# A mixer's opening as one unrolled loop: turning, projections, convolutions on VectorE, one inversion of all lengths

### Which function is being tuned?

```python
def dwconv_causal(x_cl, w):          # depthwise, 4 taps
    k = w.shape[1]
    xp = jnp.pad(x_cl, ((0, 0), (0, 0), (k - 1, 0)))
    return jax.lax.conv_general_dilated(xp, w[:, None, :], (1,), 'VALID', ...)
...
q = short_conv_silu(hidden_states @ Wq, conv_q_w).reshape(b, L, h, dk)
k = short_conv_silu(hidden_states @ Wk, conv_k_w).reshape(b, L, h, dk)
v = short_conv_silu(hidden_states @ Wv, conv_v_w).reshape(b, L, h, dv)
beta = jax.nn.sigmoid(hidden_states @ Wb)
...
q = l2norm(q)                        # x * rsqrt(sum(x * x, -1) + 1e-06)
k = l2norm(k)
v = v * beta[..., None]
kb = k * beta[..., None]
```

### Which lines change?

The two stages become one, `mixer_inputs`, with all loops unrolled. Per block it normalises and turns x, forms q with four matmuls as before, k and v with one matmul each, and convolves k and v on VectorE, four taps by one multiplication and three fused multiply-adds each. The sigmoid is computed in the loop as 0.5 * (1 + tanh(x / 2)), and the products with beta are made there by GpSimd. The sums of squares of all blocks are gathered in one PSUM tile of 64 partitions x 512; they are inverted and rooted once after the loop, spread back over the channels by 16 matmuls, and multiplied onto q, k and beta * k.

```diff
-def mixer_projections(nc, space, kept, lay, w_qkv, conv_qkv, w_b):
+def mixer_inputs(nc, space, kept, lay, w_qkv, conv_qkv, w_b):
...
+    raw = (lay.delta, lay.ms)
+    def at(n):
+        return n % B, slice(n // B * TB, n // B * TB + TB)
...
+            for n in range(NB):
+                b, cols = at(n)
+                pool.wait_ge(kv_kept, BEGUN + 2 * n + 1)
+                pool.wait_ge(beta_made, BEGUN + n + 1)
+                pool.tensor_tensor(lay.ch[:, 2, b, cols], beta[n % 2][:], lay.ch[:, 1, b, cols], ALU.mult)
+                pool.wait_ge(kv_kept, BEGUN + 2 * n + 2)
+                pool.tensor_tensor(lay.ch[:, 3, b, cols], beta[n % 2][:], v_of(n), ALU.mult).then_inc(kb_made, 1)
+            for n in range(NB):
+                b, cols = at(n)
+                pool.wait_ge(rq_kept, BEGUN + n + 1)
+                pool.tensor_tensor(lay.ch[:, 0, b, cols], lay.ch[:, 0, b, cols], spread_q[n % 2][:], ALU.mult).then_inc(q_scaled, 1)
         @block.tensor
         def _(pe):
+            def turn(n):
+                b, cols = at(n)
+                pe.wait_ge(x_ready, BEGUN + n + 1)
+                pe.wait_ge(x_kept, BEGUN + n)
+                for i in range(NT):
+                    last = pe.transpose(ps_t[:, i, :], kept.z[:, b, n // B * NT + i, :], kept.ident[:])
+                last.then_inc(turned, 1)
+            def lengths(n):
+                pe.wait_ge(sq_made, BEGUN + n + 1)
+                for j in range(2):
+                    m = 2 * n + j
+                    first = MH * (2 * NB - 1 - m)
+                    last = pe.matmul(ps_n[0:2 * NB * MH, :], members[:, first:first + 2 * NB * MH], squares[n % 2][:, j],
+                                     start=m == 0, stop=m == 2 * NB - 1, skip_group_check=True)
+                last.then_inc(n_done, 1)
+            turn(0)
             pe.wait_ge(diag_made, BEGUN + 1)
-            for j in range(3):
-                last = pe.matmul(ps_qkv[:, j, :], kept.ones[:], diag[:, j].rearrange("p k d -> p (k d)"), start=True, stop=True)
-            last.then_inc(row_done, 1)
-            pe.wait_ge(taps_made, BEGUN + 4)
-            pe.wait_ge(made, BEGUN + 4)
-            with pe.Fori(0, NTB) as blk:
-                for b in range(B):
-                    n = B * blk + b
-                    for j in range(3):
-                        pe.wait_ge(silu_done, BEGUN + 3 * n + j)
-                        for k in range(SHORT):
-                            last = pe.matmul(ps_qkv[:, j, :], w_taps[:, j, k, :], lay.x_t[:, b, bass.ds(blk * TB + k, TB)],
-                                             start=k == 0, stop=k == SHORT - 1)
-                        last.then_inc(qkv_done, 1)
-                    pe.wait_ge(b_kept, BEGUN + n)
-                    pe.matmul(ps_b[:], w_beta[:].rearrange("d h k -> d (h k)"), lay.x_t[:, b, bass.ds(blk * TB + SHORT - 1, TB)],
-                              start=True, stop=True).then_inc(b_done, 1)
-                    pe.wait_ge(sq_done, BEGUN + n + 1)
-                    pe.wait_ge(n_kept, BEGUN + n)
-                    for j in range(2):
-                        last = pe.matmul(ps_n[:, j, :], heads[:], squares[b][:, j], start=True, stop=True)
-                    last.then_inc(n_done, 1)
+            pe.matmul(ps_n[:], kept.ones[:], diag[:].rearrange("p k d -> p (k d)"), start=True, stop=True).then_inc(row_done, 1)
+            pe.wait_ge(w_loaded, BEGUN + 16 * 7)
+            for n in range(NB):
+                pe.wait_ge(x_kept, BEGUN + n + 1)
+                pe.wait_ge(raw_kept, BEGUN + 2 * n)
+                pe.matmul(ps_k[:], w[:, K], x_window(n, SHORT - 1), start=True, stop=True).then_inc(k_done, 1)
+                pe.matmul(ps_v[:], w[:, V], x_window(n, SHORT - 1), start=True, stop=True).then_inc(v_done, 1)
+                if n + 1 < NB:
+                    turn(n + 1)
+                if n == 0:
+                    pe.wait_ge(taps_made, BEGUN + 2)
+                    pe.wait_ge(padded, BEGUN + 1)
+                pe.wait_ge(q_kept, BEGUN + max(n - 1, 0))
+                for k in range(SHORT):
+                    last = pe.matmul(ps_q[n % 2][:], w_taps[:, k, :], x_window(n, k), start=k == 0, stop=k == SHORT - 1)
+                last.then_inc(q_done, 1)
+                pe.wait_ge(tanh_done, BEGUN + n)
+                pe.matmul(ps_b[:], w_beta[:].rearrange("d h k -> d (h k)"), x_window(n, SHORT - 1),
+                          start=True, stop=True).then_inc(b_done, 1)
+                if n == 2:
+                    pe.wait_ge(made, BEGUN + 5)
+                if n >= 2:
+                    lengths(n - 2)
+            lengths(NB - 2)
+            lengths(NB - 1)
+            pe.wait_ge(raw_kept, BEGUN + 2 * NB)
+            pe.wait_ge(q_kept, BEGUN + NB)
+            pe.wait_ge(rows_made, BEGUN + 3)
+            pe.wait_ge(root_made, BEGUN + 1)
+            for n in range(NB):
+                for j in (K, Q):
+                    m = 2 * n + (j == Q)
+                    if n >= 2:
+                        pe.wait_ge(rq_kept if j == Q else k_scaled, BEGUN + (n - 1 if j == Q else 2 * (n - 1)))
+                    pe.matmul(ring[m % 4][:], rows_of[:, 2 * n + j].rearrange("p h c -> p (h c)"), inverse[:],
+                              start=True, stop=True).then_inc(r_done, 1)
         @block.scalar
         def _(act):
-            with act.Fori(0, NTB) as blk:
-                for b in range(B):
-                    n = B * blk + b
-                    act.wait_ge(ch_kept, BEGUN + B * blk)
-                    for j in range(3):
-                        act.wait_ge(qkv_done, BEGUN + 3 * n + j + 1)
-                        act.activation(act_out[b][:, j], ps_qkv[:, j], ACT.Silu).then_inc(silu_done, 1)
-                        if j == 1:
-                            act.wait_ge(silu_done, BEGUN + 3 * n + 2)
-                            act.wait_ge(n_done, BEGUN + B * blk)
-                            act.activation(squares[b][:], act_out[b][:, 0:2], ACT.Square).then_inc(sq_done, 1)
-            act.wait_ge(b_kept, BEGUN + NB)
-            act.wait_ge(n_kept, BEGUN + NB)
-            for b in range(B):
-                act.activation(beta[:, b], beta[:, b], ACT.Sigmoid).then_inc(beta_ready, 1)
-            for b in range(B):
-                act.activation(norm_k[:, b], norm_k[:, b], ACT.Sqrt).then_inc(root_ready, 1)
-                act.activation(norm_q[:, b], norm_q[:, b], ACT.Sqrt).then_inc(root_ready, 1)
+            def keep_x(n):
+                act.wait_ge(turned, BEGUN + n + 1)
+                act.activation(x_window(n, SHORT - 1), ps_t[:].rearrange("p i d -> p (i d)"), ACT.Copy).then_inc(x_kept, 1)
+            def activate(n):
+                b, cols = at(n)
+                act.wait_ge(conv_chain, BEGUN + 8 * n + 7)
+                act.activation(lay.ch[:, 1, b, cols], acc[n % 2][:, 0], ACT.Silu).then_inc(kv_kept, 1)
+                act.wait_ge(conv_chain, BEGUN + 8 * n + 8)
+                act.activation(v_of(n), acc[n % 2][:, 1], ACT.Silu).then_inc(kv_kept, 1)
+                act.wait_ge(n_done, BEGUN + max(n - 1, 0))
+                act.wait_ge(q_kept, BEGUN + n + 1)
+                act.wait_ge(kv_kept, BEGUN + 2 * n + 1)
+                act.activation(squares[n % 2][:], lay.ch[:, 0:2, b, cols], ACT.Square).then_inc(sq_made, 1)
+            keep_x(0)
+            for n in range(NB):
+                b, cols = at(n)
+                act.wait_ge(k_done, BEGUN + n + 1)
+                act.activation(raw[0][:, b, cols], ps_k[:], ACT.Copy).then_inc(raw_kept, 1)
+                act.wait_ge(v_done, BEGUN + n + 1)
+                act.activation(raw[1][:, b, cols], ps_v[:], ACT.Copy).then_inc(raw_kept, 1)
+                if n + 1 < NB:
+                    keep_x(n + 1)
+                act.wait_ge(q_done, BEGUN + n + 1)
+                act.activation(lay.ch[:, 0, b, cols], ps_q[n % 2][:], ACT.Silu).then_inc(q_kept, 1)
+                act.wait_ge(b_done, BEGUN + n + 1)
+                act.wait_ge(beta_made, BEGUN + max(n - 1, 0))
+                act.activation(tanh[n % 2][:], ps_b[:], ACT.Tanh, scale=0.5).then_inc(tanh_done, 1)
+                if n >= 1:
+                    activate(n - 1)
+            activate(NB - 1)
+            act.wait_ge(inverted, BEGUN + 1)
+            act.activation(inverse[:], inverse[:], ACT.Sqrt).then_inc(root_made, 1)
+            for n in range(NB):
+                act.wait_ge(r_done, BEGUN + 2 * n + 2)
+                act.wait_ge(q_scaled, BEGUN + max(n - 1, 0))
+                act.activation(spread_q[n % 2][:], ring[(2 * n + 1) % 4][:], ACT.Copy).then_inc(rq_kept, 1)
         @block.vector
         def _(dve):
+            def normalised(n):
+                b, cols = at(n)
+                for i in range(NT):
+                    tile = n // B * NT + i
+                    last = dve.tensor_scalar(kept.z[:, b, tile, :], kept.z[:, b, tile, :], kept.mean_var[:, b, tile, 0:1],
```

(145 more changed lines are left out.)

4 lines of the change are left out of this document (removed).

### What does the profiler show before the change?

How to read it: one execution, slowest core, us unless ns; L and a number is a source line. 1 busy time by engine, 2 the same in 40 slices (tenths; PEclk the granted TensorE clock), 3 DMA queues, 4 the chain that set the end, 5 groups by cost and what they waited for, 6 DMA issues and landing times. The chain is left out here.

```text
span 2869.7 us, 50289 instructions
## 1 busy us (share of the span) xinstructions
PE 2253.8 (79%) x17983; PEld 1183.4 (41%) x17983; DVE 1928.2 (67%) x2612; ACT 924.2 (32%) x1483; POOL 1485.3 (52%) x874
## 2 busy tenths in 40 slices
PE   6518999999999999999989999567818879875282
PEld 5303444444444444444444444343315744354171
DVE  3387888888888888888888788244644567245134
ACT  3303434434443444344334343221221200221151
POOL 1134777777877777788777775410127500021404
PEclk9958999999999999999999999778958989996596
DMA  1100000000000000000000000210032200002212
GB/s 53 39 8 1 1 1 1 2 1 1 2 1 1 12 27 1 1 1 2 1 1 2 1 1 10 82 51 3 0 64 67 48 7 0 9 2 78 67 49 71
DMA packets 105872, 55.33 MB, mean 19 GB/s; under 512 B 49409, under 2 KB 100287, under 8 KB 105663
## 3 DMA queue, kind: packets, MB, share of 16 engines
q1 hardware_dynamic: 103615, 48.26, 6.4%
q0 software_dynamic: 2048, 4.20, 0.5%
HBM read 27.13 MB, written 20.97 MB: 17 GB/s over the span
## 5 line engine op out<-in xcount | busy, mean ns | idle before, releaser
L736 ACT ACTIVATE attention_heads_probs<-attention_heads_ps_s 128x1024 f32<-128x1024 f32 x512 | 524.0, 1024 | 793.3 <-PE attention_heads_ps_s L631 789.4
L787 DVE TENSOR_REDUCE attention_heads_m_parts<-attention_heads_ps_mp 128x2 f32<-128x1024 f32 x512 | 623.9, 1219 | 195.9 <-PE attention_heads_ps_mp L613 194.1
L642 PE MATMUL attention_heads_ps_o<-attention_heads_probs,attention_heads_v 128*64 128x512 f32 x2048 | 504.7, 615 | 0.0
L630 PE MATMUL attention_heads_ps_s<-attention_heads_qhh,attention_heads_khl 128*128 128x512 f32 x1024 | 464.8, 454 | 0.5 <-ACT attention_heads_probs L736 0.5
L631 PE MATMUL attention_heads_ps_s<-attention_heads_qlm,attention_heads_kh 128*128 128x512 f32 x1024 | 411.6, 402 | 0.0
L894 POOL TENSOR_TENSOR attention_heads_sum_p<-attention_heads_sum_p,attention_heads_probs 128x1024 f32<-128x1024 f32 x128 | 355.5, 2777 | 13.0 <-ACT attention_heads_probs L736 1.1
L613 PE MATMUL attention_heads_ps_mp<-attention_heads_khl,attention_heads_qhh 64*128 64x512 f32 x512 | 260.5, 509 | 107.5 <-DVE attention_heads_m_parts L787 104.7
L908 POOL TENSOR_TENSOR attention_heads_pool_tmp<-attention_heads_o_n,keep_o 128x1280 f32<-128x1280 f32 x58 | 137.6, 2372 | 309.9 <-DVE attention_heads_o_n L820 309.9
L613 PEld LDWEIGHTS attention_heads_ps_mp<-attention_heads_khl,attention_heads_qhh 64*128 64x128 f32 x512 | 95.8, 187 | 448.1 <-DVE attention_heads_m_parts L787 347.5
L802 DVE TENSOR_TENSOR attention_heads_sum_d<-attention_heads_sum_d,attention_heads_probs 128x1024 f32<-128x1024 f32 x128 | 279.3, 2182 | 1.6
L613 PE MATMUL attention_heads_ps_mp<-attention_heads_kh,attention_heads_qhh 64*128 64x512 f32 x512 | 260.5, 509 | 0.0
(11 more groups left out here) (353 smaller groups left out, 3172.0 us busy)
## 6 DMA issues: line engine op xcount, KB each, us to landing
zo_dram<-big SPq DMA_DIRECT2D x8, 640.0 KB, 3.3
attention_output_zo_in<-zo_dram SPq DMA_DIRECT2D x16, 320.0 KB, 2.9
attention_heads_qlm<-attention_heads_m_rows SPq DMA_DIRECT2D x256, 0.5 KB
xs_dram<-route_tokens_zeros SPq DMA_DIRECT2D x1, 2560.0 KB
experts_x_in<-xs_dram SPq DMA_DIRECT2D x40, 64.0 KB, 1.8
ys_dram<-experts_y SPq DMA_DIRECT2D x40, 64.0 KB, 1.6
memory_attention_x_in<-L_attn_out_dram SPq DMA_DIRECT2D x16, 128.0 KB, 2.1
x_dram<-attention_inputs_x_n SPq DMA_DIRECT2D x16, 128.0 KB, 1.8
```

The lines of the kernel that those rows point to most:

```text
L630: pe.matmul(ps_s[:, t % 2, a, :], khl[head.s][:, keys], qhh[:, block(qb)], start=True, stop=False)
L642: last = pe.matmul(ps_o[a * DH:(a + 1) * DH, :], v[head.s][:, 2 * j + a, :], probs[:, j, a, :], start=j == 0, stop=j == STEPS - 1)
L736: act.activation(probs[:, j], ps_s[:, t % 2], ACT.Exp).then_inc(exp_done, 1)
L787: dve.tensor_reduce(m_parts[:, q, 2 * half:2 * half + 2], ps_mp[:], AX.X, ALU.max).then_inc(mp_free, 1)
```

### How long did it take before?

| | before |
|---|---|
| median of 3 runs | 2867.92 us (2867.15 to 2876.66) |
| profiled execution, its own time | 2871.4 us |
| its span | 2869.7 us |
| TensorE busy | 2253.8 us (79%) |
| VectorE busy | 1928.2 us (67%) |
| GpSimd busy | 1485.3 us (52%) |
| ScalarE busy | 924.2 us (32%) |
| mean granted clock of TensorE | 0.903 |

### What did the forecast say?

TensorE was taken to bound the loop of projections, in stages with nothing beside them. Opening 6, eight blocks 76 and tail 29 us made 111 us in place of 196: 85 us less, so 2784 us, range 2766 to 2808 us.

### Did it help?

The edit saved 2.5% of the run time.

| | before | after |
|---|---|---|
| median | 2869.39 us (2867.15 to 2876.66, 4 runs) | 2793.99 us (2789.88 to 2805.70, 4 runs) |
| span of the profiled execution | 2869.7 us | 2804.0 us |
| the changed stages, in the trace | 1909.8 to 2105.7: 195.9 us | 1922.6 to 2035.5: 112.9 us |
| all that lies ahead of them | 1909.8 us | 1922.6 us |
| all that lies behind them | 764.0 us | 768.4 us |

The ratio of the times is 0.9747, with a 95% interval of 0.9707 to 0.9788: 75 us less by the medians. The profiled execution of after was the slowest of its four, 2805.7 us, so its span shows 65.7 us less only. Two further executions of the kernel after took 2813.58 and 2791.73 us; they are not in the ratio.

A forecast was written before the change was run, and what follows sets the result against it.

The forecast's parts named there:

- the eight blocks: Loop of projections: eight blocks, each nine matmuls and four transposes on TensorE, were to take 76 us in all.
- TensorE bounds the loop, 48 matmuls less are 45 us less: Loop of projections: TensorE, busy 107.3 of 118.3 us, keeps 48 of 96 matmuls at 0.94 us each; 45 us go.
- VectorE and ScalarE stay just under TensorE: Loop, per block: VectorE about 7.5 us, GpSimd's products adding perhaps one or two, ScalarE about 5.5, TensorE about 9.5.
- a block is about 9.5 us: Loop: nine matmuls and four transposes, the transposes priced at 1.30 us, make about 9.5 us a block against 14.8.
- the reciprocals were hidden except for the last: Loop of the kernel before: 6.55 us in each block, hidden but the last; one half-width reciprocal, about 3.3 us, remains.
- tail 29 us, sixteen spreading matmuls partly at the low clock: After the loop: last block 6 us, addition to root 6 us, spreading matmuls with the last product about 17 us.
- opening 6 us: Ahead of the loop: weights, diagonal and the first block's turning were to take 6 us.
- The end on the other side: Loop: waits leave TensorE at half clock and VectorE's chain adds latency; 26 us a block, 2885 us; chance of slower 0.01.
- The forecast's reading of the old tail: Kernel before, 2070 to 2105.7: TensorE nearly idle, eight to ten microseconds of full-width passes in a row on each engine.
- The feared table loads: Loads between the two activation functions, named without a size as one reason for the upper part of the range.

### Why was the prediction right, and where it was not?

The forecast was 2784 us, 85 us less; measured were 2794 us, 75 us less by the medians, and 83.0 us less in the changed stages themselves. The direction and the mechanism were right. That the sum came so near was luck: three of its terms were off and nearly cancelled, the opening (6 us forecast, 8.9 measured), the eight blocks (76 and 64.8) and the tail (29 and 39.3).

**Main cause of the outcome.** The loop of the mixer's opening was bound by TensorE and stood alone on the path, so matmuls taken from it shortened the kernel one for one. Putting the convolutions of keys and values back on TensorE, alone, made the stage 47.0 us longer and the kernel 2840.7 us: 41 us of that are six matmuls of 0.86 us in each of eight blocks, the rest is a longer opening. Making the turning a stage of its own again, alone, added 24 us (2821.7 us). Beside these two the kernel before took 2886 us instead of 2869, so the lengths of the stage are surer than the kernel times. The two are 71 of the 83 us. The remaining 12 have no run of their own, but the traces place them in the loop. A block took 14.79 us before; with the convolutions back on TensorE it took 13.66 us, 0.44 of them transposes that the old loop did not have. So 1.6 us a block went otherwise, 12.6 us in all. In the old loop TensorE waited 11.0 us for ScalarE to empty a bank of PSUM; in the new one, with its other order and its second bank for the queries, TensorE is busy without a gap. Whether the order, the bank or the unrolling took the waits away was not tested.

**The step "TensorE bounds the loop, 48 matmuls less are 45 us less"** held: six matmuls fewer in each block were worth 41 us, and TensorE was busy for 64.78 of the loop's 64.80 us.

**The step "VectorE and ScalarE stay just under TensorE"** held, with little room: VectorE had about 8 us of work in a block of 8.51, and ScalarE was busy for 36.72 of 64.80 us. The two products on GpSimd held it up by about 2 us (four normalisations 3.03 us instead of 1.11), as the forecast allowed. The Trainium skill, page "SBUF — State Buffer", section "SBUF: two separate sides", says that VectorE and GpSimd take a shared pair of ports exclusively, for a whole instruction, when a VectorE operation has two SBUF inputs (against a GpSimd operation that reads SBUF) or runs in a two-port mode. The trace agrees: beside VectorE's fused operations GpSimd's product took 2.46 us instead of 1.27, and the normalisations behind them were held up in turn.

**The step "a block is about 9.5 us"** was sized too high: 8.51 us. The transposes were priced at 1.30 us, the busy time of four in a stretch at half clock; in the loop, at full clock, they hold TensorE for 0.44. The matmuls were priced at 0.94 us, their busy time; a group of four is busy for 3.70 us, but the next starts 3.43 us behind it when TensorE does not wait, so one takes 0.86. Over the loop, 64.8 us came in place of 76.

**The step "the reciprocals were hidden except for the last"** was right for the kernel before (6.55 us stood behind its loop), but it missed what they would have cost now. With one reciprocal of the old size put into each block beside the convolution, VectorE became the bound, the block took 14.3 us and the stage 44 us more. The single inversion earned its place by making room.

**The step "tail 29 us, sixteen spreading matmuls partly at the low clock"** is the one that failed, in its last term. The tail took 39.3 us, longer than the 35.7 before. Its first part, up to the root, took 9.6 us where 12 were forecast; the spreading matmuls, forecast at 17 us with the last product, took 29.7. The spreading matmuls ran at a granted clock of 0.50, 1.2 GHz, through all 27.6 us, though one followed on the other. Made 128 rows tall they came to 1.00, 2.4 GHz, from the third on, and the stage was 12.2 us shorter. Left at 64 rows, but with six added matmuls that kept TensorE busy through the 4.9 us of waiting ahead of them, they ran at 1.00 all through and the stage was 14.0 us shorter. So it was the idle time together with 64-row matmuls that did not raise the clock again; three other variants that kept both showed 0.50 for the same 27.6 us. The Trainium skill, page "TensorE: Matmul & The Clock Gate", section "What's actually happening", has the clock at 1.2 GHz after idle time and at 2.4 after sustained work. The runs agree on the idle time and on the tall matmuls; the 27.6 us of 64-row matmuls at 0.50 differ from it, and the measurement decides.

**The step "opening 6 us"** was low by 3: 8.9 us, as the weights' transfers, the diagonal and its matmul at half clock follow on each other.

**The end on the other side**, waits that leave TensorE at half clock in all eight blocks, did not come: the loop ran at 0.98. Its price was added up wrong, too: 26 us a block would be 208 us for the loop and 243 us with the forecast's opening and tail, 47 more than 196, so about 2916 us and not 2885. The forecast's reading of the old tail, eight to ten microseconds of products in a row on each engine, is low for VectorE, whose six took 16.5 us (2089.2 to 2105.7); no term hangs on it.

**The feared table loads** between the two activation functions did not come: the trace has one load of 1.28 us ahead of the first of them and none in the loop. By the Trainium skill, page "ScalarE: Activation LUTs", section "Table sets: the hidden batching unit", functions of one set alternate without a load; the trace agrees, with SiLU and tanh alternating eight times behind that one load.

**The rest of the gap**, 83.0 us in the changed stages but 75 us in the medians, lies in unchanged stages. Those took 2673.0 and 2673.7 us in two traces of the kernel before and 2691.0 in that of after; by the timed runs of the kernel before they range from 2671 to 2703 us. In the runs of one chip they took 2690 us in the kernel before, and 2681 and 2685 us in two variants with the new code, by the medians. So the new code seems to add nothing there, but all six traces with it are longer in these stages than both without, and the question stays open.

### What carries over to other kernels?

Price each term at the clock of the place where it will run, not where its row was read, and by the time from start to start, not by busy time, where one follows on the other: four transposes priced at 1.30 us cost 0.44, and sixteen spreading matmuls priced partly at the high clock all ran at the low one. When work moves to an engine that was idle, look for what that engine did under cover; here moving the convolutions to VectorE was only worth its 47 us because the reciprocals left the loop with it. And a short wait of TensorE ahead of a run of matmuls can cost more than the wait: filling 4.9 us with six matmuls that nothing reads saved 14 us, in one run.

### What did the runs show of the hardware that was not expected?

- At a granted clock of 0.50 after 4.9 us of idle time, sixteen fp32 matmuls of 64 rows by 512 columns, back to back for 27.6 us, never raised the clock, in this trace and in those of three variants; matmuls of 128 rows in the same place were at 1.00 from the third on. At 1.00, without idle time ahead, the same 64-row matmuls held it for all of their 14.1 us.
- Eight reciprocals of 128x1024 ended no wait of TensorE in a loop whose VectorE was busy for 64.6 of 118.3 us, and cost 44 us in one where it had 8 us of 8.5 to do; the instruction took 6.54 to 6.55 us in both.
- The same first stage, in the same code, ended 7.2 us apart in two executions: TensorE's matmuls there stayed at 0.64 us a pair in place of 0.39 for longer. Over eight traces the first fast pair starts between 23.0 and 69.3 us.
